# The B and C rows of a scan layer stored to DRAM once per band and read back by broadcasting transfers

**Trace summary.** How to read it: one execution, slowest core, us unless ns; L and a number is a source line. 1 busy time by engine, 2 the same in 40 slices (tenths; PEclk the granted TensorE clock), 3 DMA queues, 4 the chain that set the end, 5 groups by cost and what they waited for, 6 DMA issues and landing times. The chain is left out here.

```text
span 4337.2 us, 74817 instructions
## 1 busy us (share of the span) xinstructions
PE 3832.3 (88%) x22806; PEld 2788.2 (64%) x22806; DVE 3180.4 (73%) x4643; ACT 2788.1 (64%) x4796; POOL 2363.8 (55%) x2504
## 2 busy tenths in 40 slices
PE   7999999999999999977888889888888888898777
PEld 6787888878787878675555545545545555455432
DVE  3767667676758585705977978878878778788898
ACT  1545445453637272747877877878778778778875
POOL 0323223232314141405877868777868778777798
PEclk9999999999999999988997978979979979889977
DMA  7565555546464744274423324424324334243100
GB/s 233 146 181 155 168 165 155 174 136 193 120 213 99 237 101 165 74 186 90 107 73 92 103 55 108 109 56 104 102 59 109 81 78 112 62 102 97 39 20 22
DMA packets 314885, 507.50 MB, mean 117 GB/s; under 512 B 190000, under 2 KB 255248, under 8 KB 314144
## 3 DMA queue, kind: packets, MB, share of 16 engines
q1 hardware_dynamic: 314432, 502.08, 42.3%
HBM read 424.94 MB, written 77.07 MB: 116 GB/s over the span
## 5 line engine op out<-in xcount | busy, mean ns | idle before, releaser
L522 ACT ACTIVATE act_h<-ps_up,b 128x448 f32<-128x448 f32 x672 | 408.4, 633 | 789.1 <-PE ps_up L640 788.9
L1013 POOL TENSOR_TENSOR h<-h,c_rows 128x448 f32<-128x448 f32 x672 | 762.9, 1135 | 103.8 <-ACT c_rows L1210 53.3
L319 POOL TENSOR_TENSOR h_low<-act_h,h_high 128x448 fp32r<-128x448 f32 x224 | 287.2, 1282 | 902.0 <-ACT h_high L527 901.9
L1000 POOL TENSOR_TENSOR u<-dxs,b_rows 128x448 f32<-128x448 f32 x672 | 763.9, 1137 | 27.0 <-ACT b_rows L1203 20.4
L1380 PE MATMUL ps_y<-h,ident 128*128 128x448 f32 x1344 | 725.5, 627 | 42.5 <-POOL h L1013 32.1
L1082 DVE TENSOR_TENSOR_SCAN ps_q<-d_a,q_last,ps_q 128x448 f32<-128x448 f32 x576 | 659.6, 1145 | 25.2 <-ACT d_a L1195 25.2
L1109 DVE TENSOR_TENSOR_SCAN h<-d_a,h_last,ps_q 128x448 f32<-128x448 f32 x576 | 645.7, 1121 | 9.7 <-PE ps_y L1380 9.6
L1307 PEld LDWEIGHTS ps_front<-win,taps 120*112 120x112 f32 x4608 | 537.8, 188 | 137.5 <-issue 136.5
L613 PE MATMUL ps_stage<-win,taps 124*112 124x112 f32 x6144 | 607.9, 260 | 2.7 <-DVE w_low L366 2.7
L613 PEld LDWEIGHTS ps_stage<-win,taps 124*112 124x112 f32 x6144 | 607.7, 178 | 3.3 <-DVE w_low L366 2.8
L1307 PE MATMUL ps_front<-win,taps 120*112 120x112 f32 x4608 | 550.1, 273 | 5.4 <-ACT win L1145 3.7
(11 more groups left out here) (93 smaller groups left out, 7118.2 us busy)
## 6 DMA issues: line engine op xcount, KB each, us to landing
taps<-in_t_dram SPq DMA_DIRECT2D x192, 896.0 KB, 5.2
taps<-in_t_dram SPq DMA_DIRECT2D x192, 672.0 KB, 4.8
xres<-in_x_dram SPq DMA_DIRECT2D x224, 168.0 KB, 2.5
x_dram<-x1o SPq DMA_DIRECT2D x224, 168.0 KB, 2.0
x1pad<-x_dram SPq DMA_DIRECT2D x96, 392.0 KB, 8.0
out_dram<-y SPq DMA_DIRECT2D x168, 224.0 KB
xpad<-in_x_dram SPq DMA_DIRECT2D x29, 1176.0 KB, 10.6
conv<-in_x_dram SPq DMA_DIRECT2D x3, 1176.0 KB, 15.3
```

Source lines behind the costliest of these rows:

```text
L319: nc.gpsimd.tensor_tensor(h_low[u % 2][:, 1, :], act_h[u % 2][:, 1, :], h_high[u % 2][:, 1, :], ALU.subtract).then_inc(h_low_ready[1], 1)
L522: nc.scalar.activation(act_h[u % 2][:, t, :], ps_up[t][:, 0:BT], ACT.Gelu, bias=b1[:, t:t + 1]).then_inc(gelu_done, 1)
L1000: nc.gpsimd.tensor_tensor(u[s % U_SLOTS][:, :], dxs[:, t, :], b_rows[n][:, :], ALU.mult).then_inc(u_done, 1)
L1013: nc.gpsimd.tensor_tensor(h[s % H_SLOTS][:, :], h[s % H_SLOTS][:, :], c_rows[n][:, :], ALU.mult).then_inc(hc_done, 1)
```

**Timings so far.**

| what | before |
| --- | --- |
| median of 3 runs | 4344.35 us |
| the profiled execution | 4339.02 us, span 4337.2 us |
| mean granted clock of TensorE | 0.916 |
| busy over the span | PE 88%, DVE 73%, ACT 64%, POOL 55% |
| the first 1880 us (layer 0) | PE busy 1738.97 us, DVE 1231.07, ACT 904.98, POOL 530.85 |
| 2400 to 3900 us, per step of layer 1 | 3.57 us (1500 us for 420 steps) |
| in that stretch: scans, gate, copy of the last q, delta on DVE, mean of one | 1145 ns, 1121 ns, 628 ns, 131 ns, 621 ns |
| in that stretch: copies of C rows by ACT | 140, 78.0 us |

**Computes.**

```python
x = silu(depthwise_conv5x5(x) + conv_b)
xs = x.reshape(B, C, L)
x_dbl = jnp.einsum('kd,bdl->bkl', x_proj_w, xs)
dts, Bs, Cs = (x_dbl[:, :R], x_dbl[:, R:R + N], x_dbl[:, R + N:])     # R = 6, N = 4
delta = jax.nn.softplus(jnp.einsum('dr,brl->bdl', dt_w, dts) + dt_b[None, :, None])
A = -jnp.exp(A_logs)
log_dA = jnp.maximum(delta[:, :, None, :] * A[None, :, :, None], LOG_EPS)
P = jnp.exp(jnp.cumsum(log_dA, axis=-1))
dB_u = delta[:, :, None, :] * Bs[:, None, :, :] * xs[:, :, None, :]
hs = P * jnp.cumsum(dB_u / jnp.maximum(P, EPS), axis=-1)
y = jnp.einsum('bdnl,bnl->bdl', hs, Cs) + xs * Ds[None, :, None]
```

**Modification.** The projection has 57 rows in place of 128 and is no longer split; delta's matmul takes plain float32 operands (one matmul per tile in place of a high and a low one). SP stores the 32 rows of B and C of a band in DRAM, and 8 transfers per band read each of them back 32 times into `b_rows` and `c_rows`; PE's spreading matmuls, ScalarE's copies and GpSimd's split are gone. Partitions run channel first, so that a transfer has 32 leading entries of 4 images x 448 pixels, the output's store too. y and ps_y have two buffers, the decay d_a seven slots at an unchanged lead of five steps, the third dxs product of a band moves to step 1 of the band itself, and the matmuls of the projection and delta stand ahead of the convolution's in steps 0 and 1 of a group and behind them elsewhere.

```diff
-DA_SLOTS = 6
+DA_SLOTS = 7
+DA_LEAD = 5
+Y_SLOTS = 2
...
-XB = 32
-DT0 = 4 * GI
-ONE = DT0 + 2 * R
-XD = N * XB
-assert GI == N and ONE < XB
+DT0 = 2 * N * GI
+ONE = DT0 + GI * R
+XD = ONE + 1
+assert (BANDS * STEPS) % DA_SLOTS == 0 and (BANDS * STEPS) % H_SLOTS == 0
...
+    bc = nc.dram_tensor("bc_dram", (BANDS, N, 2, GI, BT), F32, kind="Internal").ap()
...
-        y = sb("y", [128, BT])
+        y = [sb(f"y{i}", [128, BT]) for i in range(Y_SLOTS)]
 
         ps_front = [pb(f"ps_front{i}") for i in range(2)]
         ps_prep = [pb(f"ps_prep{i}") for i in range(2)]
-        ps_bc = pb("ps_bc")
         ps_q = [pb(f"ps_q{i}") for i in range(2)]
-        ps_y = pb("ps_y")
+        ps_y = [pb(f"ps_y{i}") for i in range(Y_SLOTS)]
...
         XD_AT = 2
-        SPLIT_AT = 3
+        STORE_XD_AT = 3
         DELTA_AT = (3, 5, 7)
         Z_AT = (4, 6, 8)
         SUM_AT = (7, 9, 11)
-        DXS_AT = (8, 10, 11)
-
-
-        SPREAD_B_AT, KEEP_B_AT = (6, 7, 8, 9), (7, 8, 9, 10)
-        SPREAD_C_AT, KEEP_C_AT = (10, 11), (11,)
-        SPREAD_C_NOW, KEEP_C_NOW = {0: 2, 1: 3}, {0: 1, 1: 2, 2: 3}
+        DXS_AT, DXS_NOW = (8, 10), 1
+
+
+        LOAD_B_AT, LOAD_C_AT, LOAD_C_NOW = (6, 7, 8, 9), (10, 11), {0: 2, 1: 3}
...
-                sp.dma_start(out.rearrange("(i c) l -> i c l", c=C)[ds(g * GI, GI), t * CB:(t + 1) * CB,
+                sp.dma_start(out.rearrange("(i c) l -> c i l", c=C)[t * CB:(t + 1) * CB, ds(g * GI, GI),
                                                                     b * BT:(b + 1) * BT],
-                             y[:, :]).then_inc(y_stored, 16)
+                             y[r % Y_SLOTS][:, :]).then_inc(y_stored[r % Y_SLOTS], 16)
+
+            def store_xd(f, b):
+
+                sp.wait_ge(xd_ready, f * BANDS + b + 1)
+                sp.dma_start(bc[b].rearrange("n k m l -> (n k m) l"), xd[0:DT0, :]).then_inc(xd_stored, 16)
+
+            def row(b, which, n):
+
+                return bc[b, n, which].partition_broadcast(CB)
+
+            def load_b(f, b, n, first=False):
+
+                if first:
+                    sp.wait_ge(xd_stored, 16)
+                else:
+                    sp.wait_ge(u_done, f * S + b * STEPS - N + n + 1)
+                sp.dma_start(b_rows[n][:, :], row(b, 0, n)).then_inc(b_in[n], 16)
+
+            def load_c(f, b, n, first=False):
+
+                if not first:
+                    sp.wait_ge(hc_done, f * S + b * STEPS - N + n + 1)
+                sp.dma_start(c_rows[n][:, :], row(b, 1, n)).then_inc(c_in[n], 16)
...
+                    b, j = s // STEPS, s % STEPS
+                    f, fb = next_band(g, b)
                     if ahead == 2 and s == S - 2 * STEPS:
                         first_slabs(g + 2)
                     while todo and unit_step[todo[0][2]] <= s + AHEAD:
                         load, k, _ = todo.pop(0)
                         load(g + 1, False, k)
+                    if ahead or b + 1 < BANDS:
+                        if j == STORE_XD_AT:
+                            store_xd(f, fb)
+                        if j in LOAD_B_AT:
+                            load_b(f, fb, LOAD_B_AT.index(j))
+                        if j in LOAD_C_AT:
+                            load_c(f, fb, LOAD_C_AT.index(j))
+                    if j in LOAD_C_NOW and not (first and b == 0):
+                        load_c(g, b, LOAD_C_NOW[j])
...
-            def split(f, b, first=False):
-
-                pool.wait_ge(xd_ready, (f * BANDS + b + 1) * 2)
-                if not first:
-                    pool.wait_ge(c_ready, (f * BANDS + b) * N)
-                nc.gpsimd.tensor_tensor(parts[:, :], xd[:, :], high[:, :],
-                                        ALU.subtract).then_inc(parts_ready, 1)
...
-                    if prepare and j == SPLIT_AT:
-                        split(f, fb)
-                    if prepare and j in DXS_AT[:-1]:
+                    if prepare and j in DXS_AT:
                         times_x(f, fb, DXS_AT.index(j))
+                    if j == DXS_NOW:
+                        times_x(g, b, TILES - 1, b == 0 and first)
+                    if prepare and j + U_AHEAD == STEPS - N:
+
+                        pool.wait_ge(xd_stored, (f * BANDS + fb + 1) * 16)
                     if s + U_AHEAD < S:
                         times_b(g, s + U_AHEAD)
                     elif more:
                         times_b(g + 1, s + U_AHEAD - S)
-                    if prepare and j == DXS_AT[-1]:
-                        times_x(f, fb, TILES - 1)
...
-                    act.wait_ge(parts_ready, f * BANDS + b)
-                nc.scalar.activation(xd[:, :], ps_prep[0][:, 0:BT], ACT.Identity,
-                                     bias=low_rows[:, 1:2]).then_inc(xd_ready, 1)
-                nc.scalar.activation(high[:, :], ps_prep[0][:, 0:BT], ACT.Identity,
-                                     scale=low_rows[:, 0:1]).then_inc(xd_ready, 1)
+                    act.wait_ge(z_done, (f * BANDS + b) * TILES)
+                    act.wait_ge(xd_stored, (f * BANDS + b) * 16)
+                nc.scalar.activation(xd[:, :], ps_prep[0][0:XD, 0:BT], ACT.Identity,
+                                     bias=one_rows[:, 0:1]).then_inc(xd_ready, 1)
...
-            def keep_b(f, b, n, first=False):
-
-                act.wait_ge(b_ready, f * B_UNITS + b * N + n + 1)
-                if not first:
-                    act.wait_ge(u_done, f * S + b * STEPS - N + n + 1)
-                nc.scalar.activation(b_rows[n][:, :], ps_bc[:, 0:BT], ACT.Copy).then_inc(b_kept, 1)
-
-            def keep_c(f, b, n, first=False):
-
-                act.wait_ge(c_ready, f * B_UNITS + b * N + n + 1)
-                if not first:
-                    act.wait_ge(hc_done, f * S + b * STEPS + n + 1)
-                nc.scalar.activation(c_rows[n][:, :], ps_bc[:, 0:BT], ACT.Copy).then_inc(c_kept, 1)
...
-                act.wait_ge(y_stored, (g * RUNS + r + 1) * 16)
-                nc.scalar.activation(y[:, :], ps_y[:, 0:BT], ACT.Copy).then_inc(y_kept, 1)
+                act.wait_ge(y_stored[r % Y_SLOTS], (y_uses(g, r) + 1) * 16)
+                nc.scalar.activation(y[r % Y_SLOTS][:, :], ps_y[r % Y_SLOTS][:, 0:BT], ACT.Copy).then_inc(y_kept, 1)
...
-                    ahead = s + DA_SLOTS - 1
+                    ahead = s + DA_LEAD
...
-                for part in range(2):
-                    mm = nc.tensor.matmul(z[:, 0:BT], dtw[part][:, t, :], parts[:, :],
-                                          start=(part == 0), stop=(part == 1))
-                mm.then_inc(z_done, 1)
-
-            def spread(which, b, n):
-
-                rows = slice(n * XB, (n + 1) * XB)
-                return nc.tensor.matmul(ps_bc[:, 0:BT], sel[rows, which, :], parts[rows, :],
-                                        start=True, stop=True)
-
-            def spread_b(f, b, n, first=False):
-
-                if n == 0:
-                    pe.wait_ge(parts_ready, f * BANDS + b + 1)
-                    if not first:
-                        pe.wait_ge(c_kept, (f * BANDS + b) * N)
-                else:
-                    pe.wait_ge(b_kept, f * B_UNITS + b * N + n)
-                spread(0, b, n).then_inc(b_ready, 1)
-
-            def spread_c(f, b, n):
-
-                if n == 0:
-                    pe.wait_ge(b_kept, f * B_UNITS + (b + 1) * N)
-                else:
-                    pe.wait_ge(c_kept, f * B_UNITS + b * N + n)
-                spread(1, b, n).then_inc(c_ready, 1)
+                nc.tensor.matmul(z[:, 0:BT], dtw[:, t, :], xd[:, :],
+                                 start=True, stop=True).then_inc(z_done, 1)
...
             def add_y(g, s):
 
                 b, t, n = s // STEPS, s % STEPS // N, s % N
                 r = b * TILES + t
+                total = ps_y[r % Y_SLOTS][:, 0:BT]
                 if n == 0:
-                    pe.wait_ge(y_kept, g * RUNS + r + 1)
-                    nc.tensor.matmul(ps_y[:, 0:BT], skip[:, t, :], xs[:, t, b * BT:(b + 1) * BT],
+                    pe.wait_ge(y_kept, g * RUNS + max(r - Y_SLOTS + 1, 0) + 1)
+                    nc.tensor.matmul(total, skip[:, t, :], xs[:, t, b * BT:(b + 1) * BT],
                                      start=True, stop=False)
-                pe.wait_ge(hc_done, g * S + s + 1 + N)
-                nc.tensor.matmul(ps_y[:, 0:BT], ident[:, :], h[s % H_SLOTS][:, :],
+                pe.wait_ge(hc_done, g * S + s + 1)
+                nc.tensor.matmul(total, ident[:, :], h[s % H_SLOTS][:, :],
                                  start=False, stop=(n == N - 1)).then_inc(y_added, 1)
...
-                    if j in SPREAD_C_NOW:
-                        spread_c(g, b, SPREAD_C_NOW[j])
-                    if more:
-                        for i, piece in schedule[s]:
+                    pieces = schedule[s] if more else []
+                    if s >= Y_LAG:
+                        for i, piece in pieces:
...
+                    if s < Y_LAG:
```

(151 more changed lines are left out.)

1 line of the change is left out of this document (removed).

**Outcome.** New time over old: 0.935, so faster.

The changed kernel takes 4061.44 us (median of 4 runs, 4053.06 to 4061.98) against 4344.78 us of the kernel before on the same chip: ratio 0.935, 95% interval 0.9328 to 0.9371, 283 us less.

What follows compares the result with a forecast made beforehand. In steady layer 1 no engine is full; VectorE's chain of scans waits on a loop through the others. Cutting 8.8% of about 2040 us saves about 180: 4344 - 180 = 4165 us, 8 times in 10 between 4070 and 4310.

Steps and rivals of the forecast that it cites:

- VectorE's waits are the price, and PE and ScalarE the way to cut them: Steady layer 1: VectorE waits 221 us per 1500 for z_log and u; less PE and ScalarE work lets these shrink.
- GpSimd's 137.2 us of standing before its split make u late: Steady layer 1: GpSimd stands 137.2 us per 1500 before the split, for ScalarE's high part, which delays u.
- a second y bank takes PE's wait: Steady layer 1: PE stands 114.6 us per 1500 for the single y bank; a second takes most of that.
- 60% of the 221 us: Assumed cut in VectorE's waits for z_log and u in layer 1: 132 us per 1500, or 8.8%.
- rows may land late and cost up to 280 us: Rows land behind slabs and taps; GpSimd, so VectorE, waits some 5 us more in each of 56 bands: about 4450 us.
- the forecast's rival: Transfer path: rows landing late add 280 us, about 4450 us; slower by over 0.5% was given 0.11.

**Why the forecast had the direction right and the time too high.**

**Main cause.** The gain is VectorE's idle time in the overlapped part of layer 1, 56.3 us in 84 steps before and 16.5 us after, over seven groups. Two parts of the change make nearly all of it: the spreading matmuls with ScalarE's copies are gone, and y has a second buffer and bank. With these two applied to the kernel before (the rows of B and C kept from the first band, and the matmuls of steps 0 and 1 of a group in the new order), it took 4078.28 us, 269 us less than the 4347.06 us of before beside it; the whole change brings 283 us. Without the spreads and copies alone it took 4221.26 us (123 us less), and the changed kernel with one y took 4144.33 us (83 us of the gain back). Both parts loosen one loop: PE and ScalarE run in their own program order and hand banks to each other, so a late handover delays what stands behind it. The changed kernel with one y shows this: from 2400 to 3300 us PE waits 60.5 us for the y copy, and VectorE's wait for z_log is 51.8 us, 23.6 with two. TensorE's granted clock is no rival: it was 0.93 in the runs of the changed kernel with one y, at 4144.33 us, and 0.92 in those of the kernel at 4078.28 us. The runs do not tell how much of the spreads' 123 us is their work (143.1 us of PE and 155.0 us of ScalarE in 1500 us) and how much the round trips. The Trainium skill (PSUM — Partial Sum Buffer, Engine vs sequencer instructions) states that the queues of ScalarE, VectorE and GpSimd are strict FIFO and that matmuls complete in program order. By that statement the traces agree: with the split left out, GpSimd's standing before the C rows, the next thing in its order, rose from 51.7 to 83.3 us in 900 us.

**That VectorE's waits are the price, and PE and ScalarE the way to cut them: right.** Its waits for z_log and u fell from 221.1 us in 1500 to 60.4 us in 1300. The work fell as summed: PE to 235.5 us a group (forecast about 240), ScalarE to 204 (200), GpSimd to 220 (221).

**That GpSimd's 137.2 us of standing before its split make u late: right, but little hung on it.** With the split left out alone, VectorE's wait for u, 58.3 us in 900 before, was gone. Its waits for z_log rose from 74.3 to 114.9 us and those for the decays from 15.2 to 24.2, so the kernel gained only 31 us; left out after the other two parts, the split brought 27 us. When the spreads went, GpSimd stood longer before the split (121.7 us in 900, 82.0 before) in a kernel 123 us faster. The length of a wait upstream did not tell what it costs.

**That a second y bank takes PE's wait: right.** It went from 114.6 us in 1500 us on the matmul to none, with 2.0 us left on its weight load, and this part was worth 83 us in the changed kernel.

**The size, "60% of the 221 us": the step that failed.** The forecast took 132 us of VectorE's idle time per 1500 us. Five groups then filled 1500 us, and 5 times 40 us is 200 us. Two things were small. The 221 us were two waits of a larger idle time: VectorE idled 56.3 us in 300, 281 us in 1500, by its busy time, which includes the waits for decays and gaps at the turn of a group. This other idle time, put at nothing, fell from 12.1 to about 4.5 us a group, 38 us per 1500. And the share was a guess without a row behind it: the two named waits fell from 44.2 to 12 us a group, by 73% in place of 60%, 161 us per 1500 in place of 132. 200 us per 1500 over the forecast's 2040 us of the overlapped part are 272 us, close to the 277.5 us measured there. That the named waits would go this far is seen without the rest of the change too: with no spreads and two y, but the split still there, they were 35.7 us in 900.

**That rows may land late and cost up to 280 us: it happened, at about a tenth of that.** Rows of 224 KB land in 2.9 and 3.1 us (medians), one step, though the rate of the transfers rose from 89 to 153 GB/s. But SP issues in program order, and a C row stands behind slabs or taps that wait for PE: at the turn of a group GpSimd stood 9.55 us for such a row, and VectorE 3.68 us for the u behind it. All of VectorE's 24.0 us of waiting for u in 1300 us come from such rows, about 5 us in a group, where the forecast's rival had put 5 us in each of its 7 bands. The kernel with all three parts gone and no transfer in their place took 4051.45 us, 10 us less than the changed one.

**Seven decay slots** brought nothing that can be measured: with six the changed kernel took 4065.78 us, 4061.44 with seven. The placing of the third dxs product, the projection of 57 rows, delta's plain float32 matmul and the order of the matmuls in steps 0 and 1 were not tried alone. Beside the two main parts and that order, 14 us are left for everything else, the split and the transfers' cost included, and the intervals of the two kernels overlap.

**What to carry to other kernels.**

The longest wait in the profile need not be the one that costs most: a wait that is taken away can come back as another, as VectorE's wait for u came back as waits for z_log and the decays. Where work stands in fixed order on several engines, price the most loaded engine's idle time from its busy time in a steady stretch, not from one or two named waits. What a part of a change is worth depends on the kernel that it is measured in: the second y was worth 143 us beside the split and 83 us without it and with the rest of the change, so measure parts together as well as singly. Broadcasting a row that many partitions need can be handed to the DMA queues when they are half idle and the row is known several steps ahead; what stands ahead of it in the issuing engine's order, and what that waits for, then matters more than its landing time.

**What the runs showed of the hardware.**

- The slabs of 392 KB landed faster in a kernel that moves more: 8.0 us before, 5.7 us after (medians). From 2400 to 3300 us the five kernels with the old store (4 leading entries of 32 channels) lie at 8.0 to 8.7 us, the three with the channel-first store (32 leading entries) at 5.4 to 5.8. No run changed the store alone, so the link is only argued. The Trainium skill (DMA: Bandwidth & Descriptors, Why a DMA increments its semaphore by 16 and not by 1) states that the slowest dimension of each side sets how many of the 16 engines a transfer uses. By that statement the old store's 4 entries would load a few engines heavily, and the slabs' landing times agree with it. It did not set the time: the kernel with the old store, spreads, single y and split gone took 4051.45 us with slabs at 8.6 us.
- The turn of delta's matmul to plain float32 cost PE little: 105 pairs of the high and low parts took 53.5 + 41.0 us in 1500 us before; after, 212 records, two for each matmul, took 116.0 us in 1300 us. That is about 19 us a group before and 23 after.
